# Pairs of products of ones placed between the first products of a two-layer attention kernel's head

### What is the reference?

```python
# layer 0
Q = x @ Wq.T + bq;  K = ctx @ Wk.T + bk;  V = ctx @ Wv.T + bv
attn = softmax(Q_h @ K_h.T / sqrt(16))            # per head h, 512 x 1024
y = concat_h(attn @ V_h) @ Wo.T + bo + x
x = (y - mean) / sqrt(var + 1e-5) * ln_gamma + ln_beta
# layer 1, weights quantized to {-1, 0, 1} * mean|W|
xn = layer_norm(x)
q = xn @ bit_quant(Wq).T + bq;  k, v = ctx @ bit_quant(Wk).T + bk, ctx @ bit_quant(Wv).T + bv
out = x + (concat_h(softmax(q_h @ k_h.T / 4) @ v_h) @ bit_quant(Wo).T + bo)
```

### Which lines change?

Ahead of each of the six table products and of tiles 0 and 2, TensorE runs two more 128 x 128 x 128 products of ones, which wait for nothing and write the first 128 columns of `po`. They are sixteen in all. Nothing reads what they write, and the first value product of a group starts its bank afresh.

```diff
 WARMING = 26
+REWARMING = 2
...
             for n in range(WARMING):
                 nc.tensor.matmul(ring[:, 0, 0:P], ones[:], ones[:], start=True, stop=True)
             for item in PLAN[-1]:
+                if item[0] in ("sk", "sq") or item in max_tiles(0)[0:4:2]:
+                    for n in range(REWARMING):
+                        nc.tensor.matmul(po[:, 0:P], ones[:], ones[:], start=True, stop=True)
                 fill(item)
```

### What does the profiler show before the change?

The page is one execution under the profiler, slowest core; times in us unless marked ns, Lnnn a source line. Parts: engine busy times, 40 slices in busy tenths (PEclk is TensorE's granted clock), DMA queues, the critical chain, the costliest instruction groups (busy, mean ns, idle before and its releaser), DMA issues.

```text
span 278.9 us, 7069 instructions; the slowest of 8 cores (271.2 to 278.9 us)
## 1 busy us (share of the span) xinstructions
PE 256.0 (92%) x2106; PEld 151.0 (54%) x2106; DVE 196.7 (71%) x371; ACT 174.2 (62%) x234; POOL 91.5 (33%) x105
## 2 busy tenths in 40 slices
PE   7788989999999998889999999979999996999893
PEld 7654656556656565435566555546455553555441
DVE  4565677886868899865956898866699985596004
ACT  2443135977877765865787775864477774379660
POOL 8180497087842585430211001520214002000221
PEclk9976899999999999977999999995899998699898
DMA  6684036600837400000301000000301001010211
GB/s 137 212 229 93 0 115 153 189 4 14 226 89 162 110 21 1 4 14 4 124 10 32 5 21 1 14 6 4 124 11 23 4 16 20 2 49 14 30 13 38
DMA packets 9534, 16.28 MB, mean 58 GB/s; under 512 B 2544, under 2 KB 5852, under 8 KB 9500
## 3 DMA queue, kind: packets, MB, share of 16 engines
q1 hardware_dynamic: 7760, 12.37, 16.9%
q0 software_dynamic: 1296, 2.41, 4.2%
q10 hardware_dynamic: 444, 1.06, 1.2%
HBM read 4.79 MB, written 0.52 MB: 19 GB/s over the span
## 4 chain that ended last, share of the span: by engine, by line
PE 76%; DMA 6%; issue 5%; DVE 5%; ACT 4%; POOL 2%; ACTq 0%; DVEq 0%; POOLq 0%
PE po L736 23%; PE ring L615 21%; PE ps L713 13%; PE ps L574 6%; PE ring L582 5%; DMA late<-w_qkv 4%; PE ring L592 3%; DVE negmax L951 2%; PE ring L623 2%; DMA dens<-strip 2%; PE ps L650 1%; DMA strip<-dens_part 1%; POOL y L1213 1%; ACT probs L895 1%; PE ring L680 1%
## 5 line engine op out<-in xcount | busy, mean ns | idle before, releaser
L951 DVE TENSOR_REDUCE negmax<-ring 128x1 f32<-128x512 f32 x256 | 162.7, 684 | 40.0 <-PE ring L615 39.6
L895 ACT ACTIVATE probs<-ps 128x1024 f32<-128x1024 f32 x128 | 129.4, 1024 | 49.6 <-PE ps L713 48.6
L615 PE MATMUL ring<-k_stack,q_stack 64*128 64x512 f32 x256 | 97.1, 472 | 5.6 <-DVE negmax L951 2.2
L713 PE MATMUL ps<-q_stack,k_stack 64*128 64x256 f32 x512 | 86.3, 315 | 1.6 <-ACT probs L895 1.2
L713 PEld LDWEIGHTS ps<-q_stack,k_stack 64*128 64x128 f32 x512 | 61.5, 193 | 17.7 <-issue 15.6
L615 PEld LDWEIGHTS ring<-k_stack,q_stack 64*128 64x128 f32 x256 | 44.0, 191 | 46.6 <-issue 43.3
L736 PE MATMUL po<-probs,vx 128*32 128x256 f32 x768 | 62.4, 409 | 0.0
L736 PEld LDWEIGHTS po<-probs,vx 128*32 128x32 f32 x768 | 16.7, 110 | 18.4 <-issue 11.1
L1146 POOL TENSOR_TENSOR attn<-attn,dens 128x128 f32<-128x128 f32 (+1 forms) x16 | 7.0, 452 | 44.7 <-DMA dens<-strip 24.2
L736 PE MATMUL po<-probs,k_split 128*32 128x256 f32 x256 | 20.1, 407 | 1.0 <-ACT o_raw L861 1.0
L1132 POOL DMA_DIRECT2D strip<-dens_part x6 | 3.9, 656 | 47.7 <-DVE dens_part L989 47.7
(11 more groups left out here) (119 smaller groups left out, 228.7 us busy)
## 6 DMA issues: line engine op xcount, KB each, us to landing
k_stack<-k_split SPq DMA_DIRECT2D x12, 256.0 KB, 4.5
k_stack<-k_split_next SPq DMA_DIRECT2D x9, 256.0 KB, 4.9
q_stack<-q_split SPq DMA_DIRECT2D x9, 128.0 KB, 2.4
attn<-o_raw SPq DMA_DIRECT2D x15, 64.0 KB, 2.0
q_stack<-q_split_next POOLq DMA_DIRECT2D x3, 256.0 KB, 2.7
q_stack<-q_split POOLq DMA_DIRECT2D x6, 128.0 KB, 2.8
dens<-strip POOLq DMA_DIRECT2D x5, 128.0 KB, 4.2
probs<-ctxT SPq DMA_DIRECT2D x1, 512.0 KB, 6.3
```

The costliest lines, as they stand in the source:

```text
L615: mm = nc.tensor.matmul(dst, q_stack[lane, 2 * g + j, at:at + P], k_stack[l][lane, 2 * g + j, BANK * kh:BANK * kh + BANK], start=True, sto ...
L713: mm = nc.tensor.matmul(ps[:, s % 2, i, HQ * j:HQ * j + HQ], k_stack[l][lane, 2 * g + j, P * kb:P * kb + P], q_stack[lane, 2 * g + j, HQ * ...
L895: nc.scalar.activation(probs[:, s % PROBS, :], ps[:, s % 2].rearrange("p i n -> p (i n)"), ACT.Exp, scale=SCALE).then_inc(probs_ready, 1)
L951: nc.vector.tensor_reduce(negmax[:, G % 2, qb, i, j, kh:kh + 1], src, AX.X, ALU.max, negate=True).then_inc(vector_emptied, 1)
```

### How long did it take before?

| | |
|---|---|
| time before, median of 3 (lowest to highest) | 279.36 us (277.83 to 279.66) |
| the profiled execution: its own time | 280.49 us |
| its span, slowest core (5), and all cores | 278.9 us, 271.2 to 278.9 us |
| mean granted TensorE clock, core by core | 0.928, 0.941, 0.941, 0.942, 0.966, 0.928, 0.946, 0.929 |
| TensorE busy | 256.0 us (92%) |
| VectorE busy | 196.7 us (71%) |
| ScalarE busy | 174.2 us (62%) |
| GpSimd busy | 91.5 us (33%) |

### Did it help?

Faster: a run takes 1.5% less time than it did.

| | before | after |
|---|---|---|
| time, median of 17 runs each | 279.99 us | 275.29 us |
| ratio of after to before | | 0.9846, 95% interval 0.9809 to 0.9883 |
| profiled execution, its own time | 280.49 us | 275.72 us |
| spans of the eight cores | 271.2 to 278.9 us | 270.1 to 274.2 us |
| mean granted clock, lowest and highest core | 0.928, 0.966 | 0.954, 0.971 |

The change is faster by 1.5%, 4.3 us of 279.99. Some executions are slower whatever the kernel, and the ratios and the means over runs in this document leave those out. A second profile of the kernel before is in the experiments; there too TensorE's clock falls in the head on six of the eight cores.

The account below looks back on a forecast made before the run. TensorE was taken to bound the head; added pairs cost 3.4 to 3.9 us, the clock gives back 4.1 us on core 0 and 2.9 on core 5, about nothing in sum: 279.2 us, range 275.0 to 283.0.

Parts of the forecast that it names:

- the mechanism forecast: In the head, pairs fill about two thirds of TensorE's waits, so the half-clock stretch vanishes on most cores.
- the likeliest case: Whole kernel: 279.2 us, within 1% of the time before, chance 0.46.
- What a pair costs: In the head: 0.65 us a pair; four pairs without a wait before them cost 2.6 us, two in ScalarE waits nothing.
- The two pairs before the first tile: Ahead of (sq,0) and (sk,0,0): partly covered by a wait for VectorE, costing 0.8 us on core 0, 1.3 on core 5.
- What the clock gives back: From first tile to first scores: 4.1 us regained on core 0, 2.9 us on core 5.
- about nothing: Sum of added cost and regained clock: -0.7 us on core 0, +1.0 us on core 5.
- What the head loses or gains should move the end: After the head TensorE stays over 90% busy nearly everywhere, so time lost or gained there should move the end.
- The strongest way to the other side: In the head the clock falls anyway, four uncovered pairs take about twice as long: near 284 us; slower by over 1%, 0.26.
- Faster by over 1%: Later stages: the fuller head must keep later stretches at full clock too; faster by over 1%, chance 0.28.

### Why was the prediction right in its range and wrong in its size?

**The main cause of the gain is that TensorE's clock no longer falls in the head**, the stretch up to the first scores. In the profile before, seven of eight cores ran 6.8 or 10.2 us between the first tile and the first scores at half clock. The fall began after the first or the second of two waits of 0.93 us in which TensorE did nothing; with the change no core falls. Every core starts its scores at 41.2 to 42.0 us, where the two profiles of the kernel before have 41.2 to 44.2 us and 39.3 to 47.1 us. With the same sixteen products moved behind the table products, every core fell again and the kernel took 280.18 us, 1.0035 of the time before. With only the four products in the two waits no core fell, and it took 276.08 us, 0.9878 of it. That was the mechanism forecast, but it was forecast to be paid for in full: the likeliest case was 279.2 us, within 1% of the time before. The measured 275.29 us lies 0.3 us inside the lower end of the range, and that it isn't outside is luck.

**What a pair costs: mis-sized.** The prediction took 0.33 us for a product of ones and 0.65 us for a pair from the 26 products that open the kernel (8.47 us). These don't run at one speed. The stretches of their line on core 5 after, with busy time (records) of products and weight loads:

```profile
1.00:6.00 5.00, 4.53 (x21) 4.56 (x22) 1.00 0.70 161
6.00:9.00 3.00, 3.00 (x27) 3.00 (x26) 1.00 0.86 221
```

Up to 6 us there are 21 records in 4.5 us; then 27 in 3 us, 0.11 us each, which makes 0.22 us a product and 0.44 us a pair. The first ones went at half speed, though the clock's column shows 1.00 there. The Trainium skill, "TensorE: Matmul & The Clock Gate", Part 1, says that the throttled state is the default and that activity releases it; the halved spacing at 6 us agrees. The four pairs with no wait ahead of them cost 23.1 - 21.4 = 1.7 us by the cores at full clock, and not the 2.6 us of the forecast. The forecast also had a pair fill about two thirds of a wait of 0.93 us; it fills half, and 0.48 us are left.

**The two pairs before the first tile: mis-sized.** They were put down at 0.8 to 1.3 us. From the end of the last projection to the first tile it is 2.83 to 3.04 us with them, on all eight cores, and 2.48 to 2.70 us in the profile without them in which only the pairs in the two waits stay. So the two cost 0.4 us together; the rest of them falls into a wait for VectorE (0.49 us on core 0).

**What the clock gives back: right on core 0.** 4.1 us was forecast there (25.5 against 21.4 us). In the second profile of the kernel before the distance from the first tile to the first scores is 25.5 us with 10.2 us of half clock and 21.3 us with none. With the right prices of the pairs the sum of the head is 4.1 - 1.7 - 0.4 = 2.0 us for a core with a fall of 10.2 us, and core 0 started its scores 2.3 us earlier. That is what turns "about nothing" into a gain. Core 5 started them 2.5 us earlier, but for another reason in part. Its fall between first tile and first scores was 6.8 us, worth 2.9 us, and that distance shrank by only 1.2 us (24.3 to 23.1). The other 1.3 us lie before its first tile, where it had waited 1.97 us for `x` and then run some 3.4 us at half clock. The pairs come after that and have no part in it.

**"What the head loses or gains should move the end": only in part.** Core 0 gained 278.8 - 271.4 = 7.4 us, of which 2.3 us lie ahead of the first scores; behind the head its half-clock time went from 29.9 to 15.7 us. In the mean of the cores the scores start only 0.9 to 1.2 us earlier, and the mean core is 2.5 us faster (274.0 and 271.4 us, rounded). With four products of ones in each place instead of two the scores started 2.3 us later and the mean core was 2.3 us slower, as the prediction's rule says. Eight products late in the head made the first scores 1.8 us later and the mean core only 0.2 us slower (271.8 against 271.6 us), while its half-clock time fell from 21.8 to 16.5 us. Moving the pairs behind the table products put the scores 3.2 us or more later; the mean core lost 1.8 us and the kernel 1 us. So time in the head does move the end, but it also moves how much half clock the later stages meet, and the prediction's sum had no term for that.

**The slowest of eight cores.** The forecast reckoned with two single cores. A fall hits some cores and not others: in the second profile of the kernel before two cores had none in the head and took 269.3 and 269.7 us, and six took 269.8 to 279.8 us. Over the runs the slowest core was on average 3.4 us above the mean core before (277.4 and 274.0 us, 20 runs on one chip; 3.7 and 3.9 us in two later groups of 9 and 7 runs), and 2.3 us with the change (273.7 and 271.4 us, 15 runs). A smaller spread is in the time in full. That it is the head's fall that made the spread is likely, but later falls differ from core to core too. With the pairs in the two waits left out the mean core lost 0.8 us against the whole change, one core of the profile still fell, and the kernel took 277.71 us, 0.9954 of the time before.

**The strongest way to the other side did not come.** It needed the clock to fall all the same, with the pairs at about twice the price. One core of the kernel without the pairs in the waits shows it: there two products of ones took 0.88 us (26.78 to 27.66 us, at half clock) instead of 0.44, and the core took 278.5 us.

**What stays open.** "Faster by over 1%", which was given a chance of 0.28, came, and the prediction had tied it to later stages that keep full clock too. That is shown only weakly. Behind the head the profile of the change has 19.5 us of half clock in the mean, and the two of the kernel before have 24.6 and 18.1 us. Over all runs the whole half-clock time of a core fell from 27.6 to 17.5 us, 1.6 to 2.8 us more than the 8.5 and 7.3 us that the two profiles of the kernel before have in the head. So 0.9 to 1.2 of the mean core's 2.5 us lie ahead of the first scores, and where the rest comes from is open. Why the kernel with the two pairs in the waits alone, whose scores start 2.3 us earlier, does not end earlier is known in part: its cores have 21.8 us of half clock instead of 17.5. Over the cores and runs of the kernel before a core was 0.30 us longer for each us of half clock, so by an estimate from that these 4.3 us cost 1.3 of the 2.3 us. What in the start of the scores sets the later falls isn't shown.

### What carries over to other kernels?

Look for short waits just ahead of a stretch at half clock, and fill those waits first: four products in two waits of 0.93 us did for this clock what sixteen did, at no cost in the head. Price a filler where the engine is at full clock, by the spacing of its records, and not as a mean over products that start the kernel. Look for each fall by itself: one that starts ahead of the filler is not the filler's to prevent. On a kernel that ends with its slowest core, look at every core: a fall that only some of them have can be worth more than its mean.

### What did the runs show of the hardware that was not expected?

- Cores with the same instructions and the same two waits of 0.93 us differ: in one execution of the kernel before TensorE was busy 2.22 us of 4 on one core and kept 1.00, and 2.54 us of 4 on another and fell to 0.50. The Trainium skill, "TensorE: Matmul & The Clock Gate", Part 1, says that what the monitor sees does not start with the kernel, so that one kernel differs from run to run. These two cores of one execution are in keeping with that and don't prove it.
- The granted clock of the records is 1.00 in the first 6 us, while products of ones there are spaced as at half clock (21 records in 4.5 us, then 27 in 3 us).
- Waits of 1.54, 1.97, 2.16 and 2.70 us for `x` were each followed by a fall; waits of up to 1.72 us at the same place on other cores were not.
- A delay of 1.8 us of all first scores moved the mean core by 0.2 us, in a kernel whose TensorE is over 90% busy, and its half-clock time by 5.3 us the other way. A delay of 2.3 us in another kernel, with the half-clock time as it was (17.3 and 17.5 us), moved it by 2.3 us.
